# Expert stages: GpSimd waits for the landing of a tile's two indirect transfers before it issues those of the next tile

## The diff under test

After Pool has issued the two indirect transfers of a tile, it waits until both have landed, before it goes on to the waits and transfers of the next tile. The semaphore and the value are those that VectorE already waits for, before it writes the same buffer again. The function is used in layers 0, 1 and 2.

```diff
                 for h in range(HALVES):
                     nc.gpsimd.indirect_dma_start(out=k.answers, out_offset=bass.IndirectOffsetOnAxis(at[:, i % AT_DEEP, h:h + 1], 0),
                                                  in_=y[:, i % Y_DEEP, h, :], in_offset=None).then_inc(y_out[i % Y_DEEP], 16)
+                pool.wait_ge(y_out[i % Y_DEEP], y_base[i % Y_DEEP] + 32 * (i // Y_DEEP + 1))
```

## What the kernel has to compute

```python
router_probs = softmax(einsum('bsd,de->bse', x, gate_w) + gate_b)
expert_values, expert_indices = top_k(router_probs, k=2)
expert_values = expert_values / (sum(expert_values) + 1e-09)
h = gelu(einsum('bsd,edi->bsei', x, ew1) + eb1)              # 8 experts, 128 -> 512
all_outputs = einsum('bsei,eid->bsed', h, ew2) + eb2         # 512 -> 128
weights_E = (one_hot(expert_indices, 8) * expert_values[..., None]).sum(axis=2)
moe_out = einsum('bse,bsed->bsd', weights_E, all_outputs)
return x + _mlp(x, sh_w1, sh_b1, sh_w2, sh_b2) + moe_out
# layer 1: top-1 of 8 experts, 128 -> 512 -> 128
# layer 2: top-2 of 8 experts, gated: act = h0 * silu(h1), 128 -> 256 -> 128
```

## Where the time went without the edit

| | |
|---|---|
| time, median of 3 runs | 2670.43 us (2665.06 to 2670.78) |
| profiled execution | 2680.27 us, span 2678.5 us |
| PE busy | 2087.0 us (78%) |
| DVE busy | 1489.4 us (56%) |
| ACT busy | 1164.1 us (43%) |
| POOL busy | 436.7 us (16%) |

### Profiler output for the unedited kernel

One profiled execution on the slowest core, in us unless ns is written; L12 is line 12 of the kernel. 1 busy time (PEld: TensorE's weight loads), 2 busy tenths in 40 slices (PEclk: granted clock), 3 DMA queues, 4 the chain that ended last, 5 costly groups with the idle time before them and its releaser, 6 DMA issues. The chain is left out here.

```text
span 2678.5 us, 41593 instructions
## 1 busy us (share of the span) xinstructions
PE 2087.0 (78%) x14039; PEld 1341.7 (50%) x14039; DVE 1489.4 (56%) x4128; ACT 1164.1 (43%) x2345; POOL 436.7 (16%) x522
## 2 busy tenths in 40 slices
PE   3413898567835889999999999999585189999976
PEld 3302796346722545555555555555475044444445
DVE  5527222542165657776767767766343665667424
ACT  1112453323420556666666666665121114555532
POOL 0360352033402440000000000000254100000000
PEclk9856898767957999999999999999798556889768
DMA  3410563044415000000000000000553322223001
GB/s 118 135 44 0 191 232 123 20 124 149 157 32 149 26 32 1 1 1 1 1 1 1 1 1 1 1 1 1 173 190 119 116 67 89 75 71 103 5 10 32
DMA packets 120520, 173.63 MB, mean 65 GB/s; under 512 B 16168, under 2 KB 79504, under 8 KB 119872
## 3 DMA queue, kind: packets, MB, share of 16 engines
q1 hardware_dynamic: 108304, 141.97, 16.8%
q0 software_dynamic: 11584, 23.91, 2.5%
q10 hardware_dynamic: 432, 5.19, 0.5%
HBM read 68.27 MB, written 45.40 MB: 42 GB/s over the span
## 5 line engine op out<-in xcount | busy, mean ns | idle before, releaser
L1892 ACT ACTIVATE t_p<-t_p,t_low 128x512 f32<-128x512 f32 x512 | 369.9, 722 | 326.6 <-DVE t_low L1963 321.5
L1963 DVE CUSTOM_DVE_ANT_0 t_p<-bank,L2t_skewed 128x512 f32<-128x512 f32 x512 | 332.7, 688 | 289.5 <-PE bank L1785 263.2
L129 PE MATMUL pair<-ident,t_p 128*128 128x128 f32 x2048 | 282.6, 280 | 16.3 <-ACT t_pT L1900 7.3
L129 PEld LDWEIGHTS pair<-ident,t_p 128*128 128x128 f32 x2048 | 219.6, 141 | 113.5 <-issue 109.1
L2292 ACT ACTIVATE alibi_p<-pair 128x1024 f32<-128x1024 f32 (+1 forms) x192 | 168.9, 884 | 185.1 <-PE pair L2179 184.8
L2351 DVE CUSTOM_DVE_ANT_0 alibi_junk<-bank,alibi_later 128x512 bf16<-128x512 f32 (+1 forms) x256 | 150.7, 623 | 99.6 <-PE bank L2191 97.3
L2043 POOL COPY t_wide<-t_inverse 128x512 f32<-128x512 f32 x64 | 39.4, 616 | 890.8 <-DVE t_inverse L1979 881.9
L2191 PE MATMUL bank<-alibi_k_aug,alibi_q_aug 32*128 32x512 f32 (+1 forms) x256 | 107.4, 573 | 35.4 <-DMA alibi_k_aug<-aug_k 16.2
L1785 PE MATMUL bank<-t_k_hi,t_q_hi 64*128 64x512 f32 x512 | 127.9, 496 | 4.8 <-DVE t_low L1963 4.5
L1785 PEld LDWEIGHTS bank<-t_k_hi,t_q_hi 64*128 64x128 f32 x512 | 47.7, 183 | 163.2 <-issue 150.1
L1807 PE MATMUL pair<-t_pT,t_v 128*64 128x512 f32 x512 | 123.8, 605 | 1.5 <-DVE t_hT L1986 1.5
(11 more groups left out here) (494 smaller groups left out, 4506.8 us busy)
## 6 DMA issues: line engine op xcount, KB each, us to landing
L0moe_w<-L_packed SPq DMA_DIRECT2D x39, 578.0 KB
L2moe_w<-L_packed SPq DMA_DIRECT2D x39, 450.0 KB
L1moe_w<-L_packed SPq DMA_DIRECT2D x23, 578.0 KB
alibi_q_aug<-aug_q SPq DMA_DIRECT2D x8, 1024.0 KB, 7.6
alibi_k_aug<-aug_k SPq DMA_DIRECT2D x8, 1024.0 KB, 7.6
L2t_skewed<-bias_table SPq DMA_DIRECT2D x16, 448.0 KB, 9.2
slots<-g ACTq DMA_DIRECT2D x3, 1690.0 KB, 10.5
L0moe_xs<-slots SPq DMA_DIRECT2D x39, 130.0 KB, 3.4
```

Source lines behind the costliest of these rows:

```text
L129: last = nc.tensor.transpose(out[0:piece.shape[1], j * P:j * P + piece.shape[0]], piece, ident[0:piece.shape[0], 0:piece.shape[0]])
L1892: nc.scalar.activation(p[:, u % RING, :], p[:, u % RING, :], ACT.Exp, bias=low[:, u % 16:u % 16 + 1], scale=-1.0, accum_out=sums[:, n % 2, ...
L1963: nc.vector.tensor_tensor_reduce(out=p[:, u % RING, :], in0=score_ps[h][:], in1=skewed[:, (n % PAIRS) * 2 + h, start:start + SEQ], scale=- ...
```

## On the chip

The kernel now needs 3.3% more time.

The kernel with the wait takes 2759.33 us (median of 10 runs, 2751.69 to 2784.48), against 2670.60 us before on the same chip: 1.0331 times the time, with a 95% interval of 1.0297 to 1.0365. That is 88.7 us more.

What follows compares the result with a forecast made beforehand. Pool's loop was to bound the expert stages at 4.5 us a tile; 0.75 us on each of 62 tiles (47 us) plus 0.9 us on each of 39 (35 us) made about 80 us, so 2750 us, range 2695 to 2830 us.

Steps and rivals of the forecast that it cites:

- A tile costs Pool at least two issues plus a landing: Pool's loop in the expert stages: a tile costs at least 2.23 us + landing + 0.76 us.
- TensorE's 3.7 us a tile: Expert stages of layers 0 and 1 before the change: TensorE sets the pace, busy 139.09 of 141.60 us.
- 1.5 for the landing: Pool's loop: estimated landing of a tile's second transfer, completion included, 1.5 us, giving 4.5 us a tile.
- 0.76 to start again: Pool's loop: some 0.76 us from the answers being ready (352.54) to Pool's start (353.30).
- 0.6 us for the completion: Pool's loop: the completion behind the last data, within the 1.5 us estimated for landing.
- the 3.9 us that were called the floor: Pool's loop: least time for a tile, with 0.9 us as the floor for landing.
- 0.9 us was taken as the time from the second issue to its last data: Pool's second transfer: 0.9 us from issue end to last data, at the stage's quiet end and amid the weights burst.
- VectorE and TensorE fall back to Pool's pace: Expert stages: Pool sets the pace at 4.5 us a tile; with three answers buffers VectorE, then TensorE, follow.
- Layer 2 was to lose 0.9 us on each tile, 35 us: Layer 2 expert stage: 0.9 us added to each of 39 tiles, 35 us.
- layers 0 and 1 0.75 us, 47 us: Expert stages of layers 0 and 1: 0.75 us added to each of 62 tiles, 47 us.
- The wait would hide: Rival: semaphore within 0.7 us of issue; kernel stays at 2671 us (no change 0.06) or gains a few us (faster 0.03).
- Pool's idle time of 1.51 us: Pool's idle time per tile before the change: some 0.76 us to start again, only about 0.75 us slack.

## Looking back

### Why the prediction was right, and where one of its terms was off

The kernel was forecast to take 2750 us, some 80 us more than before, and took 2759.33 us, 88.7 us more.

The main cause: after the change Pool's loop over the tiles contains the landing of the tile's second transfer, and this loop, not TensorE, sets the pace of all three expert stages. Pool's starts are 4.65, 4.46 and 4.68 us a tile apart instead of 3.69, 3.66 and 3.55 us. With the wait moved to the tile before, so that a landing runs beside the next issue, the kernel took 1.0003 times the time of before: the loss comes from the serial landing. How much it is depends on the loads of weights and rows that go through the DMA engines at the same time. The stages took 359.8 us before and 456.4 us with the wait, 96.6 us more. With the wait and no loads after the start of a stage, they took 375.4 us. Not all of this difference of 81.0 us is a shorter landing, since without the wait fewer loads help too: with only the weights left out the stages took 348.4 us without the wait and 397.5 us with it, so that the wait cost 49.1 us there instead of 96.6 us.

Point by point:

- *A tile costs Pool at least two issues plus a landing, and this exceeds TensorE's 3.7 us a tile.* Right. The issues take 2.23 us, and in the middle of layer 0 Pool then sat idle for 2.70 us in most tiles, ended by the landing of its own transfer: 4.92 us a tile.
- *The loop was put at 2.23 + 1.5 for the landing + 0.76 to start again = 4.5 us, everywhere.* The mean came to 4.46 to 4.68 us, but by luck: the landing was mis-sized in both of its parts, and the two errors went against each other. From the last data to Pool's next start only 0.6 to 0.7 us pass, quiet or loaded, where the sum had 0.6 us for the completion and 0.76 us for the restart. And under load the data are done 2.0 us after the issue, where the sum had 0.9 us. So where nothing is loaded, landing and restart together take 1.53 us, not the 1.5 + 0.76 = 2.26 us that were summed. A tile then takes 3.76 us, less than the 3.9 us that were called the floor, and the wait costs only about 3 us in each of layers 0 and 1. Where loads run, the two together are 2.70 us in the middle of layer 0 and 2.33 us in the middle of layer 2.
- *0.9 us was taken as the time from the second issue to its last data, both in the quiet tail and amid a burst.* In the quiet tail this held: the second issue ends at 465.27 and its data at about 466.2, 0.9 us later. Amid a burst it missed for the kernel with the wait. There the issue ends at 386.37 and the data at 388.4, 2.0 us later. In the kernel before, weights were issued 0.64 us ahead of Pool's first transfer (352.66 and 353.30 us), so that both transfers went through behind the burst, which was nearly over. In the changed kernel VectorE and Pool are released by the same landing, the weights are issued 0.37 us behind Pool's first transfer (384.52 and 384.15 us), and the burst comes between the two transfers. The change shifted the order on the DMA engines, and the rows of before show only the old one. A tile in the run with the wait and six answers buffers fits this: the weights came first, as before, the second issue ended at 371.5 us and the data of both transfers by 372.6 us, 1.1 us later, and it took 3.95 us. No run changed the order alone.
- *VectorE and TensorE fall back to Pool's pace, with three answers buffers.* Right: VectorE waited for landings 65 times, for 218.2 us in all. With six buffers in place of three the kernel took 1.0302 times the time of before (interval 1.0259 to 1.0345, against 1.0297 to 1.0365 with three), and the stages grew by 84.1 us instead of 96.6 us: the number of buffers is a small part of it.
- *Layer 2 was to lose 0.9 us on each tile, 35 us; layers 0 and 1 0.75 us, 47 us.* The stages lost 42.7 us in layer 2, and 36.4 + 17.5 = 53.9 us in the other two. The losses were 22% and 15% above the two terms. Layer 2 lost most because Pool's loop of even 3.75 us is longer than the 3.55 us that a tile took before. With the wait and no loads layer 2 took 146.2 us, 9.9 us more than before, and 21.2 us more than the 125.0 us that it took without the wait and with the weights left out.
- *The wait would hide if the semaphore arrived within 0.7 us of the issue, in Pool's idle time of 1.51 us.* Without loads this nearly happens: landing and restart take 1.53 us. Under the loads of the changed kernel they take 2.33 to 2.70 us, and it does not.

The rows that show the order are those of the DMA queues. In the kernel before, after the issue of the weights at 352.66 us, two windows of one tile, 353.8 to 355.8 us and 355.8 to 356.8 us, read as follows (packets, MB, share of the 16 engines; q1 carries the weights and rows, q0 Pool's transfers):

```profile
352.66 0.49 SPq L692 DMA_DIRECT2D L0moe_w<-L_packed  x1
...
q1 hardware_dynamic: 276, 0.66, 98.3%
...
q0 software_dynamic: 64, 0.13, 36.6%
q1 hardware_dynamic: 140, 0.06, 22.6%
```

Both transfers of the tile (64 packets, 0.13 MB) are in the second window, at the end of the burst. So what kept the engines busy until 356.4 us was at last Pool's own data; the prediction put it down to the weights.

The Trainium skill, page "DMA: Bandwidth & Descriptors", section "Anatomy of one DMA — SWDGE (gpsimd) path", puts one such transfer at 2.0 us fixed plus its bytes at 436 GB/s, which makes an estimate of about 2.2 us for 64 KB. By the trace of the kernel with the wait it is 2.50 us from the start of the quiet second issue (468.06) to Pool's next start (470.56), restart included, and 3.66 us under load (385.41 to 389.07): near the figure of the Trainium skill only where nothing else moves. The same page of the Trainium skill, section "Queues, rings and completion order", says that a DMA engine takes turns between the queues that have work. The windows above do not show an even share in the kernel before: for 2.0 us all packets are SyncE's, although Pool's first issue had ended at 354.26. Whether Pool's descriptors were already visible to the engines then, no run here shows. The section "Rules for kernel authors" of that page of the Trainium skill advises to issue early and to wait late, "the fixed setup cost overlaps"; the run with the wait one tile behind agrees, at 1.0003.

### What to carry to other kernels

Before a wait on a transfer goes into the loop of the engine that issues it, compare issue time plus landing with the pace of the stage, and take the landing from a stretch in which the other queues are as busy as they will be: here landing and restart took 1.53 us in quiet and 2.70 us under load. Ask too what else the same landing releases, since it can put a load in front of the next transfer. If a limit on transfers in flight is wanted, wait for those of one tile earlier; here the kernel then took 1.0003 times the time of before. More buffers behind the serial loop bought little: the stages grew by 84.1 us with six instead of 96.6 us with three.

### What the runs showed of the hardware that was not expected

- In the windows read here, a transfer of Pool that meets a burst of weights and rows on SyncE's queue gets its data through as the burst ends, not in the middle of it: at 387.8 to 388.4 us, with the burst from 385.8 to 388.2 us. A difference of 1 us in the order of issue goes with this: with the weights issued 0.64 us ahead of Pool's first transfer both went through at the end of the burst, and with the weights 0.37 us behind it only the second was late.
- Loads of rows (130 KB in packets of some 520 bytes) and of weights cost more together than the sum of each alone. Against the stage with the wait and no loads, in layer 0, rows alone cost 4.2 us, weights alone 18.0 us, and both 33.4 us. Why is not settled.
- With no loads in the stage, single tiles still took longer: in layer 2 four of 38, of 4.1 to 4.5 us instead of 3.75 us, started at 1971.87, 1998.86, 2025.45 and 2052.42 us, 27 us apart. In each of the four the DMA view has one packet of a queue that it names `instruction`; this is the row of the first, from 1971.8 to 1976.3 us:

```profile
q8 instruction: 1, 0.02, 1.9%
```

One more such packet, at 1956.2 us, fell behind the data of its tile's second transfer, and that tile took 3.76 us. In the changed kernel single tiles of 5.5 to 6.4 us stand among those of 4.92 and 4.56 us, and those that started at 363.06, 389.07 and 415.62 us (6.2 to 6.3 us) hold a packet of q8 too. That these packets hold up a transfer is what the rows suggest; no run tried it.
- The granted clock of TensorE was 0.95 and 0.91 in the changed stages of layers 0 and 2, against 1.00 and 0.97 before, where it idled less (busy for 139.09 of 141.60 us in layer 0, against 147.66 of 178.00 us). Since Pool's waits ended with its own landings, this does not set the pace.
